# Re-ordering the hand-over from routed expert units to the second attention

## The chip, the cores and the metric

The kernel runs on one core of one Trainium2 chip. The metric is the device time of one execution in microseconds (us); less is better. A core has TensorE (matmuls, into PSUM), VectorE, ScalarE, GpSimd and SyncE (SP here), each with its own instruction list that it works through strictly in order. They meet only at semaphores. Transfers are issued by SP, ScalarE or GpSimd and are carried out by 16 DMA engines. In the profile the engines are called PE (and PEld for its weight loads), DVE, ACT, POOL and SP.

## The reference, cut to what matters

Sixteen sequences of 128 rows by 256 columns pass through two layers. What the change touches is the end of the first and the beginning of the second:

```python
# layer 0: mixture of experts, added to x
routed = sum over the two chosen experts of weight * expert(x)   # 16 experts
shared = sum over two shared experts of expert(x)
x = x + shared + routed
# layer 1: attention along the 256 columns, 16 query heads over 4 key heads, 8 wide
q = Wq @ layernorm(x) + bq;  q = q * cos + rotate_half(q) * sin
scores = q @ k.T / sqrt(8);  attn = softmax(scores);  out = Wo @ (attn @ v) + bo
x = x + out
# then a feed-forward whose three weights are made ternary:
scale = mean(abs(W)) + eps;  W_q = clip(round(W / scale), -1, 1) * scale
```

## The kernel before, in words

The kernel writes out one list, PIECES, of named pieces of work with numbers. Every engine walks the same list in order and does, of each piece, what its own table names. So the place of a piece in the list sets its place in every engine's instruction list at once. PSUM tiles are handed out in the order of the list too: the late expert units and the weight sums share a ring of four banks ("st"), the maxima, the queries of the second attention and the transposed maxima share a ring of three ("max"). TensorE fills a tile only after the tile that held the same bank before it has been emptied.

The experts run as 40 units (10 shared ones, 24 routed ones of two blocks each, 6 shared ones at the end: units 34 to 39). A unit is a piece "hidden" (gate and up products, ScalarE's gelu, VectorE's product), "split" (two half-precision parts), "down" (second product) and "evict". The list runs two units ahead: down i, hidden i+2, evict i, split i+2, and then what the table `among` puts after unit i. A shared unit's evict is VectorE's add of its result to the rows (L1790). A routed unit's result is stored to DRAM by SP.

Between units 33 and 39 the list weaves in what leads over to the second attention. "gather" n makes GpSimd issue four indirect transfers (L911) that bring back the two expert results of the two sequences of pair n; the buffer holds two pairs. "combine" t adds the weighted results to sequence t on VectorE (L1851) and takes statistics. "rows2" n lets GpSimd make the reciprocal root for pair n (L917, L919); VectorE normalises pairs 0 and 1, GpSimd all later ones (L584). "q1" t is the query product on TensorE with VectorE's rotation (L1873). "q1r" t splits a query into three bfloat16 parts in five operations (L569 to L579), on VectorE for the sequences in DVE_SPLITS and on GpSimd for the others; the same piece lets SP stack the parts of the first four sequences into the score operand by six transfers each (L758). "abs", "wsum" and "quant" belong to the ternary weights: ScalarE's sum of magnitudes (L1068), a small TensorE sum with VectorE's scale (L1804, L1808), and the ternary values by quarters (L1822, L1824); the last quarter of the third weight is followed by seven small constants (L1835 to L1842).

The second attention has 32 steps, 8 for each group of four sequences. In each step four "max" pieces score the maxima (two tiles each: TensorE, then two VectorE reductions, L1886). Three steps behind them come the scores "st" (ScalarE's exponentials, L1075) and the products with the values "pv". "msplit", "mt" and "stack" turn the maxima of two steps into rows of the score operand; "stack" is two GpSimd transfers (L936). `around(s)` puts other pieces behind the four maxima of step s: in step 1 the sums of sequences 4 to 7, in steps 3 to 5 their queries, in step 5 gathers 4 and 5, and, in steps 2 and 3, the four ternary quarters of the third weight.

Of the kernel before, what the change touches and what calls it, by code (L numbers as in the profile page):

```python
# [21 lines left out]
NG = B // GB  # L22
# [8 lines left out]
HD = P // H  # L31
# [64 lines left out]
DVE_SPLITS = (0, 1, 3)  # L96
# [51 lines left out]
def experts():  # L148
# [6 lines left out]
    among[LATE - 1] = [("gather", 0), ("abs", 2)]  # L155
    among[LATE] = [("wsum", 2)]
    among[LATE + 2] = [("combine", 0), ("combine", 1), ("rows2", 0), ("gather", 1)]
    among[LATE + 3] = [("q1", 0), ("q1", 1), ("q1r", 0), ("q1r", 1)]
    among[LATE + 4] = [("combine", 2), ("combine", 3), ("rows2", 1)]
# [11 lines left out]
    p += [("q1", 2), ("q1", 3), ("q1r", 2), ("q1r", 3), ("gather", 2), ("gather", 3)]  # L171
# [3 lines left out]
def around(s):  # L175
# [4 lines left out]
    if g == 0 and o in (2, 3):  # L180
        for k in range(2):
            side[2 + k] += [("quant", 2, 2 * (o - 2) + k)]
    if g + 1 < NG:
# [7 lines left out]
        if o == 3:  # L191
            side[0] += [("keys", g + 1)]
            side[1] += [("q1", t)]
            side[2] += [("q1r", t)]
            side[3] += [("q1", t + 1)]
        if o == 4:
            side[0] += [("q1r", t + 1)]
            side[1] += [("q1", t + 2)]
            side[2] += [("q1r", t + 2)]
            side[3] += [("q1", t + 3)]  # L200
        if o == 5:
            side[0] += [("q1r", t + 3)]
            side[3] += [("gather", 2 * g + 4), ("gather", 2 * g + 5)] if g + 2 < NG else []
# [176 lines left out]
def build(nc, a):  # L380
    with ExitStack() as ctx:  # L381
# [198 lines left out]

        def normalise_pair(eng, n):

            for t in (2 * n, 2 * n + 1):
                eng.tensor_scalar(xn3[:, t % GB, :], acc[:, t, :], mv[0][:, t, 0:1], rstd[0][:, t:t + 1], ALU.subtract, ALU.mult)\  # L584
                    .then_inc(ln_done[0], 1)
# [3 lines left out]
        def _(sp):  # L589
# [152 lines left out]
            def q1(n):  # L742
# [11 lines left out]
                if g == 0:  # L754

                    for r, term in enumerate((0, 1, 2, 0, 1, 0)):
                        at = 64 * i + HD * r
                        sp.dma_start(QS[0][at:at + HD, p, :, :].rearrange("r h k -> r (h k)"), qsplit[:, j, term, :])\  # L758
                            .then_inc(q_stacked[j], 16)
# [46 lines left out]
            does = dict(at=at, split_keys=split_keys, rowsin=first_routed_rows, raw=load_raw, down=down, evict=evict, keys=keys, q1r=q1, take=take,  # L806
# [158 lines left out]
        def _(act):  # L965
# [111 lines left out]

            def take(t):
# [29 lines left out]
            def hidden_hi(n):  # L1108
                e = n % EB
                act.wait_ge(*empty("gate4", n))  # L1110
                if e == 0 and n:
# [4 lines left out]
                        evict=evict, ct=ct, abs=magnitudes, st=st, take=take, xt4=xt4, ffn=ffn)  # L1116
# [887 lines left out]
```

## Time and profile before

| | us |
|---|---|
| median of 3 runs | 753.95 |
| lowest, highest of the 3 | 746.66, 762.02 |
| the profiled execution | 750.07 |
| its span, first to last instruction | 747.5 |
| TensorE, VectorE, ScalarE, GpSimd busy | 550.5, 472.4, 323.9, 263.3 |

The mean granted TensorE clock of that execution is 0.867 of full speed. A row of the page's slices gives it over time: it is at 9 tenths for most of the first 300 us and lower in the slices from there to some 400 us. The busy times are sums over the span, over stages with different limits; what a stage is limited by is read from the order of its instructions and from what each waited for. Times in the rows below are microseconds from the first instruction, "idle before" in brackets with the instruction that ended it.

### The profile page before, as it was taken

To read this page: it belongs to the slowest core of one execution; us is meant where nothing else is said; L and a number is where in the kernel's file an instruction comes from. 1 tells how busy PE (TensorE), PEld (TensorE's weight loads), DVE (VectorE), ACT (ScalarE), POOL (GpSimd) and SP (SyncE) were. 2 spreads that over 40 slices of the span, in tenths; PEclk is the share of its full clock that TensorE was granted. 3 is DMA by queue.
4 is the path that set the end of the run, shared out by engine and by line. 5 is a ranking of instruction groups with operands and counts; after the bars stand their busy time and mean duration, and the time that the engine had idled before them with its cause. 6 is when DMAs were issued, how large, how long until landed. Compare 5 with 4: busy or idle time off the path is not lost. (4 is left out here: it accounts for less than half of the span.)

```text
span 747.5 us, 11853 instructions
## 1 busy us (share of the span) xinstructions
PE 550.5 (74%) x4251; PEld 321.5 (43%) x4251; DVE 472.4 (63%) x1077; ACT 323.9 (43%) x486; POOL 263.3 (35%) x325
## 2 busy tenths in 40 slices
PE   2599999857887587752477775778775888767887
PEld 1277778744566465430132232234231343222454
DVE  2478475575568675477875986655874766880442
ACT  1023564524435656100124643444662547757622
POOL 3003666875300000335356146523533141021423
PEclk9899999976979989775577879679896999989999
DMA  9960521443346868146036104610025201101100
GB/s 262 304 168 29 180 68 43 114 126 115 90 91 142 201 136 232 29 71 118 3 68 119 33 23 83 131 21 17 31 52 110 33 15 38 21 15 34 33 29 28
DMA packets 92796, 64.60 MB, mean 86 GB/s; under 512 B 44081, under 2 KB 86723, under 8 KB 91779
## 3 DMA queue, kind: packets, MB, share of 16 engines
q1 hardware_dynamic: 88643, 55.17, 30.7%
q0 software_dynamic: 4096, 8.69, 4.5%
q8 instruction: 34, 0.56, 0.3%
q14 instruction: 23, 0.19, 0.1%
HBM read 31.00 MB, written 20.19 MB: 68 GB/s over the span
## 5 line engine op out<-in xcount | busy, mean ns | idle before, releaser
L1886 DVE TENSOR_REDUCE M<-ps 128x2 f32<-128x512 f32 x256 | 163.6, 682 | 64.0 <-PE ps L1128 63.3
L1075 ACT ACTIVATE RW<-ps 128x1024 f32<-128x1024 f32 x128 | 128.0, 1025 | 170.7 <-PE ps L1128 170.5
L1128 PE MATMUL ps<-RS 128*128 128x128 f16 (+3 forms) x912 | 92.1, 260 | 24.9 <-issue 14.0
L1128 PEld LDWEIGHTS ps<-RS 128*128 128x128 f16 (+1 forms) x912 | 78.6, 126 | 38.7 <-issue 22.8
L1128 PE MATMUL ps<-RW,Vs 128*32 128x256 f32 x1024 | 80.8, 441 | 9.1 <-ACT wqkvo L1087 7.7
L1128 PE MATMUL ps<-RS,RW 48*128 48x256 bf16 (+1 forms) x448 | 56.1, 301 | 23.7 <-DVE M L1886 18.4
L911 POOL DMA_INDIRECT RW<-expert_scratch,pos x32 | 31.1, 972 | 112.5 <-DMA expert_scratch<-RS 103.5
L1128 PE MATMUL ps<-tmp,xrow 48*128 48x256 bf16 x256 | 32.1, 337 | 38.8 <-DVE M L1886 31.1
L953 POOL TENSOR_TENSOR RS<-RS,RW 128x512 f16<-128x512 f32 x32 | 36.6, 1156 | 62.5 <-ACT RW L1113 62.5
L1128 PE MATMUL ps<-RW,RS 50*128 50x512 bf16 (+1 forms) x224 | 43.7, 380 | 14.3 <-DMA RW<-mrows 6.3
L1128 PEld LDWEIGHTS ps<-RS,RW 48*128 48x128 bf16 (+1 forms) x448 | 30.0, 102 | 50.9 <-DVE M L1886 25.7
L1128 PEld LDWEIGHTS ps<-RW,Vs 128*32 128x32 f32 x1024 | 29.2, 120 | 42.6 <-issue 18.0
L1472 DVE BATCH_NORM_STATS2 stats<-acc 128x6 f32<-128x256 f32 x64 | 24.0, 417 | 22.9 <-DMA acc<-in_x 22.0
L1044 ACT ACTIVATE RS<-RS,fac 128x256 f16<-128x256 f32 x40 | 20.3, 507 | 41.9 <-DVE RS L1753 41.7
L1128 PE MATMUL ps<-xrow,tmp 50*128 50x512 bf16 x128 | 28.9, 457 | 12.4 <-DMA xrow<-mrows 11.2
L1128 PEld LDWEIGHTS ps<-tmp,xrow 48*128 48x128 bf16 x256 | 10.1, 102 | 62.4 <-DVE M L1886 39.9
L1128 PE MATMUL ps<-RS,tern_gate 128*128 128x512 f16 x128 | 32.9, 380 | 5.3 <-DVE RS L1939 5.2
L1128 PE MATMUL ps<-RS,tern_up 128*128 128x512 f16 x128 | 33.7, 387 | 3.8 <-DVE RS L1930 3.8
L898 POOL DMA_INDIRECT sorted_scratch<-xrow,spot x32 | 32.7, 1023 | 8.8 <-issue 8.8
L890 POOL TENSOR_TENSOR RW<-tmp,RW 128x768 f16<-128x768 f32 x18 | 30.4, 1704 | 9.5 <-ACT RW L1021 9.3
L1939 DVE SCALAR_TENSOR_TENSOR RS<-ps,ffn_c,RS 128x512 f32<-128x512 f32 x32 | 23.2, 743 | 15.5 <-PE ps L1128 12.7
L1128 PE MATMUL ps<-RS,wqkvo 128*128 128x512 f32 x64 | 30.8, 630 | 1.3 <-ACT RS L970 1.3
(244 smaller groups left out, 970.0 us busy)
## 6 DMA issues: line engine op xcount, KB each, us to landing
expert_scratch<-RS SPq DMA_DIRECT2D x24, 256.0 KB, 2.8
RW<-in_wg SPq DMA_DIRECT2D x6, 384.0 KB, 6.2
RW<-in_wu SPq DMA_DIRECT2D x6, 384.0 KB, 6.1
RW<-in_w SPq DMA_DIRECT2D x3, 768.0 KB, 7.3
q_scratch<-RS SPq DMA_DIRECT2D x12, 192.0 KB, 2.7
acc<-in_x SPq DMA_DIRECT2D x4, 512.0 KB, 7.7
RS<-in_ctxT SPq DMA_DIRECT2D x8, 256.0 KB, 4.5
RS<-in_ctx SPq DMA_DIRECT2D x4, 512.0 KB, 5.5
```

The costliest lines, as they stand in the source:

```text
L890: pool.tensor_tensor(W_parts[:, experts, m, 1, :], scaled[:, h, :, :], W_parts[:, experts, m, 0, :], ALU.subtract)\
L898: pool.indirect_dma_start(xs, bass.IndirectOffsetOnAxis(spot[:, n:n + 1], 0), rows[:, t, :], None)\
L911: pool.indirect_dma_start(yk[:, t % GB, k, :], None, ys, bass.IndirectOffsetOnAxis(pos[:, 2 * t + k:2 * t + k + 1], 0))\
L953: pool.tensor_tensor(hlo[:, e, :], h_sb[:, e % 2, :], hhi[:, e, :], ALU.subtract).then_inc(h_lo, 1)
L1044: act.activation(yhi[:, i % 2, :], y_sb[:, i % 2, :], ACT.Copy, scale=fac[:, 4:5]).then_inc(y_hi, 1)
L1075: act.activation(PT[:, k, :, :].rearrange("p i k -> p (i k)"), tile("st", n, 2), ACT.Exp, scale=float(HD) ** -0.5)\
L1128: return pe.matmul(out, lhsT, rhs, start=first, stop=last)
L1472: dve.bn_stats(stats[n % 2][:, t, :], acc[:, t, :]).then_inc(ln_stats[n % 2], 1)
L1886: dve.tensor_reduce(M[:, 2 * p + kv // 2, at:at + 2], tile("smax", 2 * n + i).rearrange("p (a b) -> p a b", a=2), AX.X, ALU.max).then_inc( ...
L1939: dve.scalar_tensor_tensor(out=h_sb[:, e % 2, :], in0=tile("gate4", n), scalar=ffn_c[:, 1:2], in1=s_sb[:, e % 2, :], op0=ALU.mult, op1=ALU ...
```

## The change

Nothing that is computed changes; pieces change their places, and one its engine.

- Gathers 0 and 1 both stand behind unit 33; gather 1 stood behind the first normalised pair. Gathers 2 and 3 stand behind unit 37, ahead of queries 2 and 3; they stood behind them.
- The third weight's sum stands behind unit 35 instead of 34, with the first of its ternary quarters. The other three quarters move from steps 2 and 3 of the attention to steps 6 and 7.
- The sums of sequences 0 and 1 stand one unit sooner, behind unit 35; so do queries 0 and 1 and the sums of sequences 2 and 3. Queries 2 and 3 stand between units 38 and 39, no longer behind 39.
- Query 3 is split by GpSimd instead of VectorE.
- SP's stacking gets a piece of its own, q1s. The stack of query 1 is issued by ScalarE (piece q1a) behind unit 37; SP stacks queries 2 and 3 behind unit 39. In later groups q1s stands straight behind q1r.

```diff
-DVE_SPLITS = (0, 1, 3)
+DVE_SPLITS = (0, 1)
...
-    among[LATE - 1] = [("gather", 0), ("abs", 2)]
-    among[LATE] = [("wsum", 2)]
-    among[LATE + 2] = [("combine", 0), ("combine", 1), ("rows2", 0), ("gather", 1)]
-    among[LATE + 3] = [("q1", 0), ("q1", 1), ("q1r", 0), ("q1r", 1)]
-    among[LATE + 4] = [("combine", 2), ("combine", 3), ("rows2", 1)]
+    among[LATE - 1] = [("gather", 0), ("gather", 1), ("abs", 2)]
+    among[LATE + 1] = [("wsum", 2), ("quant", 2, 0), ("combine", 0), ("combine", 1), ("rows2", 0)]
+    among[LATE + 2] = [("q1", 0), ("q1", 1), ("q1r", 0), ("q1s", 0), ("q1r", 1)]
+    among[LATE + 3] = [("q1a", 1), ("combine", 2), ("combine", 3), ("rows2", 1), ("gather", 2), ("gather", 3)]
+    among[LATE + 4] = [("q1", 2), ("q1", 3), ("q1r", 2), ("q1r", 3)]
...
-    p += [("q1", 2), ("q1", 3), ("q1r", 2), ("q1r", 3), ("gather", 2), ("gather", 3)]
+    p += [("q1s", 2), ("q1s", 3)]
...
-    if g == 0 and o in (2, 3):
-        for k in range(2):
-            side[2 + k] += [("quant", 2, 2 * (o - 2) + k)]
+    if g == 0 and o in (6, 7):
+        side[1] += [("quant", 2, 1 if o == 6 else 3)]
+        if o == 6:
+            side[3] += [("quant", 2, 2)]
...
+        def stack_rows(eng, n, r, term):
+
+            i, p = n % 2, n // 2
+            at = 64 * i + HD * r
+            eng.dma_start(QS[0][at:at + HD, p, :, :].rearrange("r h k -> r (h k)"), qsplit[:, n, term, :]).then_inc(q_stacked[n], 16)
...
-                        at = 64 * i + HD * r
-                        sp.dma_start(QS[0][at:at + HD, p, :, :].rearrange("r h k -> r (h k)"), qsplit[:, j, term, :])\
-                            .then_inc(q_stacked[j], 16)
+                        stack_rows(sp, n, r, term)
...
+            def second_queries(n):
+
+                act.wait_ge(q_split[n % 2], n // 2 + 1)
+                for k in range(NG):
+                    act.wait_ge(xd_stored[k], 16)
+                for r, term in enumerate((0, 1, 2, 0, 1, 0)):
+                    stack_rows(act, n, r, term)
```

LATE is 34, the first of the last six shared units; among[LATE + 1] is what follows unit 35.

## Rows read from the trace of the kernel before

**Rows 1.** Windows: length; PE, PEld, DVE, ACT, POOL busy; granted clock; DMA share; GB/s.

```profile
300.00:304.00 4.00, 3.59 (x10) 1.56 (x10) 0.99 (x5) 0.19 (x1) 3.09 (x4) 0.50 0.32 88
...
345.00:349.00 4.00, 0.00 (x0) 0.00 (x0) 0.45 (x1) 0.00 (x0) 1.04 (x2) 0.50 0.74 110
...
358.66:379.73 21.07, 11.61 (x66) 4.70 (x66) 17.33 (x37) 4.27 (x5) 8.01 (x11) 0.62 0.04 10
...
402.48:415.77 13.29, 10.50 (x121) 3.89 (x117) 10.69 (x20) 8.63 (x11) 3.98 (x5) 0.89 0.40 78
```

**Rows 2.** Timeline of TensorE, weight sum to unit 37: start, us, operation, [idle before].

```profile
298.73 0.35 PE L1128 MATMUL ps<-wsum,ones_f 128*128 128x1 f32 x2 [2.56 <-ACT tern_down L1068]
300.41 0.80 PE L1128 MATMUL ps<-RW,RS 128*128 128x256 f16 x3 [1.33 <-DVE acc L1790]
...
304.19 2.74 PE L1128 MATMUL ps<-RS,RW 128*128 128x256 f16 x12
```

**Rows 3.** Timeline of VectorE, unit 34 to the sum of pair 2.

```profile
299.57 0.74 DVE L1790 SCALAR_TENSOR_TENSOR acc<-ps,fac,acc 128x512 f32<-128x512 f32 x1
...
308.03 0.48 DVE L1777 SCALAR_TENSOR_TENSOR RS<-RS,fac 128x256 f16<-128x256 f32 x1
...
312.02 1.00 DVE L1851 SCALAR_TENSOR_TENSOR acc<-RW,topw,acc 128x256 f32<-128x256 f32 x2
...
325.34 1.00 DVE L1851 SCALAR_TENSOR_TENSOR acc<-RW,topw,acc 128x256 f32<-128x256 f32 x2
...
329.54 0.73 DVE L584 TENSOR_SCALAR RS<-acc,mv,rstd 128x256 f32<-128x256 f32 x2 [1.16 <-POOL rstd L919]
...
333.89 0.88 DVE L1873 SCALAR_TENSOR_TENSOR RS<-ps,bq,rope 128x256 f32<-128x256 f32 x2 [0.83 <-PE ps L1128]
...
337.34 1.28 DVE L1886 TENSOR_REDUCE M<-ps 128x2 f32<-128x512 f32 x2
...
348.55 1.00 DVE L1851 SCALAR_TENSOR_TENSOR acc<-RW,topw,acc 128x256 f32<-128x256 f32 x2 [4.10 <-DMA RW<-expert_scratch,pos]
```

**Rows 4.** Timeline of GpSimd: gather 0's fourth issue, query 2's split, gather 2, pair 2's root.

```profile
303.22 0.95 POOL L911 DMA_INDIRECT RW<-expert_scratch,pos  x1 [0.30 <-issue]
...
333.13 0.72 POOL L569 TENSOR_TENSOR RS<-RS 128x256 f32<-128x256 f32 x1 [3.63 <-DVE RS L1873]
...
336.52 1.06 POOL L911 DMA_INDIRECT RW<-expert_scratch,pos  x1 [0.16 <-issue]
...
352.89 0.22 POOL L917 TENSOR_SCALAR var<-mv 128x2 f32<-128x2 f32 x1 [6.54 <-DVE mv L1858]
```

**Rows 5.** Timeline of VectorE: ternary quarters of the third weight in steps 2 to 4.

```profile
363.34 0.48 DVE L1822 TENSOR_SCALAR RS<-wqkvo,half 128x512 f16<-128x512 f32 x1
...
364.52 1.28 DVE L1886 TENSOR_REDUCE M<-ps 128x2 f32<-128x512 f32 x2
...
377.06 0.47 DVE L1822 TENSOR_SCALAR RS<-wqkvo,half 128x512 f16<-128x512 f32 x1
...
379.73 1.28 DVE L1886 TENSOR_REDUCE M<-ps 128x2 f32<-128x512 f32 x2
```

**Rows 6.** Windows of 1 us at the end of gather 0, columns as in the first group.

```profile
305.00:306.00 1.00, 1.00 (x7) 0.73 (x5) 0.00 (x0) 0.31 (x1) 0.00 (x0) 0.50 0.31 98
306.00:307.00 1.00, 1.00 (x7) 0.69 (x6) 0.03 (x1) 0.25 (x1) 0.00 (x0) 0.50 0.00 0
```

**Rows 7.** Line 911, all gathers: ns min/median/max, first and last start.

```profile
L911 POOL DMA_INDIRECT RW<-expert_scratch,pos x32: 942/953/1187, 299.4 to 484.0; - x32
```

**Rows 8.** Timeline of SP's queue: the stacking transfers.

```profile
321.97 22.25 SPq L758 DMA_DIRECT2D xrow<-RS  x24
```

**Rows 9.** Timeline of ScalarE: the first exponential of the second attention.

```profile
366.42 1.02 ACT L1075 ACTIVATE RW<-ps 128x1024 f32<-128x1024 f32 x1 [47.22 <-PE ps L1128]
```

**Rows 10.** Timeline of TensorE: value products in steps 5 and 6.

```profile
402.21 1.93 PE L1128 MATMUL ps<-RW,Vs 128*32 128x256 f32 x16
...
406.67 1.07 PE L1128 MATMUL ps<-RW,Vs 128*32 128x256 f32 x16
```

More of the change, by code:

```diff
@@ L193, in around @@
             side[1] += [("q1", t)]
-            side[2] += [("q1r", t)]
+            side[2] += [("q1r", t), ("q1s", t)]
             side[3] += [("q1", t + 1)]
         if o == 4:
-            side[0] += [("q1r", t + 1)]
+            side[0] += [("q1r", t + 1), ("q1s", t + 1)]
             side[1] += [("q1", t + 2)]
-            side[2] += [("q1r", t + 2)]
+            side[2] += [("q1r", t + 2), ("q1s", t + 2)]
             side[3] += [("q1", t + 3)]
         if o == 5:
-            side[0] += [("q1r", t + 3)]
+            side[0] += [("q1r", t + 3), ("q1s", t + 3)]
             side[3] += [("gather", 2 * g + 4), ("gather", 2 * g + 5)] if g + 2 < NG else []
@@ L804, in down4 @@
                 sp.dma_start(a["out"][GB * g:GB * g + GB].rearrange("b s d -> s b d"), acc[:, GB * g:GB * g + GB, :]).then_inc(stored, 16)
-            does = dict(at=at, split_keys=split_keys, rowsin=first_routed_rows, raw=load_raw, down=down, evict=evict, keys=keys, q1r=q1, take=take,
+            does = dict(at=at, split_keys=split_keys, rowsin=first_routed_rows, raw=load_raw, down=down, evict=evict, keys=keys, q1s=q1, take=take,
                         inv=inverses, down4s=down4)
@@ L1115, in _ @@
             does = dict(xt=xt, q=q, s=s, at=at, rows1=rows1, xt2=xt2, route=route, high=high, hidden=hidden, split=split,
-                        evict=evict, ct=ct, abs=magnitudes, st=st, take=take, xt4=xt4, ffn=ffn)
+                        evict=evict, ct=ct, abs=magnitudes, q1a=second_queries, st=st, take=take, xt4=xt4, ffn=ffn)
             for what, *n in PIECES:
```

## The prediction

> **What bounds it now.** I first read the table of stages and looked for a stretch in which nothing computes. From 345 to 349 us TensorE's idle is whole and VectorE works 0.45 us of 4, while the DMA engines are 0.74 busy; from 300 to 304 TensorE is busy, but at a granted clock of 0.50, its low level (1.2 GHz) [rows 1]. Then I followed the engines in order of time through the hand-over from the last expert units to the second attention, and asked of each late instruction what it had waited for.
>
> Two holes stand there. On TensorE the matmul for the weight sum idles 2.56 us for ScalarE, and the down product of unit 35 another 1.33 us for VectorE's add of unit 34 (299.57 + 0.74); so unit 37's hidden product starts at 304.19 [rows 2, 3]. The cause of the second wait is the ring of four PSUM banks: tile n must wait until tile n-4 is emptied, and the weight sum's tile ahead of unit 35 shifts which tile that is. On VectorE, the first maxima begin at 337.34 and five pairs follow without a gap, then the sum of pair 2 idles 4.10 us for its gather [rows 3]. That gather was issued only at 336.52, behind query 2's split on the same queue [rows 4]. Everything after hangs on VectorE's and TensorE's in-order lists, so a microsecond gained here should reach the end unless a later wait takes it back.
>
> **The change, part by part.**
>
> *The weight sum moves one unit down.* Without its tile, unit 35's down product needs the bank that unit 35's own up tile left, which is long free, and runs at about 296.2, where TensorE now goes idle (298.73 - 2.56). Unit 37's gate tile then follows unit 34's down tile and waits for 300.31 [rows 2, 3]. It starts near 300.4, not 304.19: **-3.8 us**. Its own 2.74 us at the low clock I leave as they are; at full clock it would be half, so the bounds are -3.8 and -5.2. VectorE's split of unit 37, at 308.03 with the next operation possible at 308.4, then leaves VectorE free at 304.7 [rows 3].
>
> *Ahead of the first sum now stand the weight sum's three one-column operations and a ternary quarter.* A quarter is 1.18 us (363.34 to 364.52); the seven constants behind the last one are 2.67 - 1.18 = 1.5 us, so three such are 0.6 [rows 5]. VectorE reaches the sum of pair 0 at 306.5. Its gather is the same as before: the fourth issue starts at 303.22 and the DMA engines fall silent at 306.0 [rows 4, 6]. So the wait is near 0; its bounds are 0 and 5 us (the gather of pair 2 landed 7.0 us after its fourth issue, 336.52 + 4 x 1.25, under other traffic, this one in 1.8). I take 0, since the queue carries nothing else in this stretch. The sum starts at 306.5 instead of 312.02: **-5.5 us**. Gather 1 is issued straight behind (four at 0.95, with 0.3 between them [rows 7]), ends at 309.5 on GpSimd, just as the pair's statistics (3.0 us after the sum starts) ask GpSimd for the reciprocal root: its cost is hidden with no slack, at most 0.5 us.
>
> *The same chain, reshuffled.* From the first sum to the second (325.34) is 13.3 us. Unit 39's product, add and split now come behind the two queries, unit 38's add leaves: 1.5 us against 0.7, +0.8. From the second normalisation (329.54) TensorE's queries are read last at 333.89, +4.35. Now unit 39's down product stands behind them: unit 35's took 304.19 - 300.41 = 3.8 us at the low clock, 1.9 at full, and 0.7 of add follow [rows 2, 3]. So the first maxima come 7.0 to 8.9 us after the second normalisation, against 7.8 now. VectorE's split of query 3, some 2.5 us up to 337.34, goes to GpSimd and is what pays for this. I take 7.3: -0.5. The first maxima begin at 337.34 - 5.5 + 0.8 - 0.5 = 332.1.
>
> *ScalarE's six query transfers.* SP issues 24 in 22.25 us, 0.6 us each where it does not wait [rows 8]. This trace has no DMA issued by ScalarE; 0.6 us is the nearest row, 1.3 (an indirect one of GpSimd with its gap) the upper bound: 4 to 8 us. ScalarE idles 47.22 us there, until the first exponential of the second attention at 366.42 [rows 9], and the rows are wanted at 332. Started after unit 39's split (as now the second sum, 13.3 us after the first: about 320), they land by 329 even at the upper bound. SP is freed of six issues, and stacks queries 2 and 3 some 16 us ahead of their use. Cost 0, gain 0; transfers later than 332 would hold up the first maxima by as much.
>
> *Gathers 2 and 3 ahead of the splits of queries 2 and 3.* GpSimd starts them once the second root is done, near 325, instead of 336.52; eight take 10 us. Even at the old 12.0 us from first issue to use (336.52 to 348.55) pair 2 is there at 337, and VectorE, after five pairs of maxima (7.1 us), asks at 339.2 [rows 3, 4]. The stall goes: **-4.1 us**; bounds -2.0 and -4.1. Late next is GpSimd itself: gathers until 335.1, two splits at 3.4 us (333.13 to 336.52) until 341.9, while the sums of pair 2 ask it 4.3 us after they begin (352.89 - 348.55), at 343.5. Covered by 1.6 us; were it gone, what is late is pair 2's normalisation and behind it the first row maxima's transfer.
>
> *Ternary quarters.* They leave steps 2 and 3: four quarters and the constants, 6.2 us of VectorE. There it is not always the last to arrive: TensorE's chain of scores and queries at the low clock keeps part. Bounds 2.7 (the last quarter and constants, when TensorE had already filled the bank) and 6.2; I take 4.0. Three and the constants, 5.0 us, return in steps 6 and 7, where VectorE is busy 10.69 of 13.29 us; its holes can hide 2.6 at most, and the holes next to the moved pieces, an estimate, less than 1 [rows 1, 5]. Cost 2.4 to 5.0, I take 4.0: net 0, bounds -3.8 and +2.3.
>
> **Sum:** -5.2 at the first maxima, -4.1 for the stall, 0 for the quarters: **-9.3 us**. The profiled execution took 750.07 (span 747.5), 3.9 under the median 753.95 of three runs that lie 15 us apart. The sum gives 740.8 on the one and 744.7 on the other; I take 743 between them.
>
> **A rule against the change.** Twelve gathers move beside other VectorE work, the last eight beside normalisation, adds and query products. In the trace all 32 take 942 to 1187 ns, whatever VectorE does beside them [rows 7]. I therefore leave them at 0.95. The Trainium skill ("SBUF — State Buffer", SBUF: two separate sides) says that a GpSimd-issued DMA cannot write its descriptors while VectorE holds the shared port pair in a two-port mode; in its section on the bandwidth-pool intuition one of 620 ns takes about 3100 ns so. By that factor of five, as an estimate, eight gathers would need 40 us and the time would be near 771.
>
> **Rivals.**
> 1. *GpSimd's queue becomes the bound (slower).* The gathers now stand before the splits, pair 2's and 3's roots and the first row-maxima transfer, all on that one queue. It decides when eight gathers last so long that the 1.6 us of cover and the 9.3 us gain are both eaten: 0.95 + 10.9 / 8 = 2.3 us each. At 3 us each it gives 743 + 16.4 - 1.6 = 758. The longest gather seen is 1.19 us, which speaks against it. 6%; the Trainium skill's page on SBUF, named above, is all that speaks for it.
> 2. *TensorE's clock stays low in steps 6 and 7.* There it is granted 0.89, and a value product takes 1.07 us; just before, at the low level, 1.93 [rows 1, 10]. The quarters put holes of about 1.2 us into TensorE's work. All of TensorE's 10.50 us there are 9.3 at full clock and 18.7 at half; of the 8.2 more, its 2.8 idle us hide a third: +5.4 at most, and I take +4, since the clock would not be low throughout. This gives 747. For it: every stretch here in which TensorE waits much is at 0.5 to 0.6. 20%.
> 3. *The clock rises instead.* Steps 2 and 3 without quarters: TensorE's 11.61 us at 0.62 would be 7.2 at full clock, 4.4 less; with as much again in steps 4 and 5, an estimate, up to -8 more, 735. For it speaks that the gaps close; against it, that TensorE waits for every maximum anyway. 15%.
> 4. *Not what it says: no gain.* The gather lands late in its new place, or the bank order is not the cause, and each saved wait turns up at the next bank: 750 to 754. 9%.
> The forecast itself, 737 to 747, has 50%.
>
> **Numbers.** A difference of 2% (15 us) is about what a measurement of this kernel can tell from no change, so faster means below 738.9 and slower above 769.0. The forecast lies in between; rival 3 and the low edge of the forecast make faster 20%. Rival 1 and a draw from the upper end of runs that spread by 15 us make slower 6%. The range 732 to 756 takes in rivals 2 and 3, most of 4, and the bounds of the gathers and quarters; rival 1's cases and the farthest ends stay out.
>
> **What would show it.** Right, if in the new trace unit 37's hidden product starts near 300.4 with no weight-sum wait before unit 35; the first sum near 306.5; first maxima near 332; no DMA wait before pair 2's sum, near 339; gathers at 0.95 us. Wrong, if the first sum waits for its gather, if the first scores wait for ScalarE's transfers, if GpSimd's splits end after pair 2's sums, or if steps 6 and 7 grow by more than 5 us.

## The result, and the profile after

The changed kernel took 741.39 us, the median of 4 runs (739.11 to 745.78), beside 751.44 for the kernel before, also 4 runs (746.66 to 762.02). The ratio is **0.9877, 95% interval 0.9831 to 0.9922**: 5.9 to 12.7 us less, by the interval; the forecast was -9.3 and 743. The ratio is taken from the fast runs alone, those within 1.5% of the fastest run of their kernel, and 762.02 is not one of them.

| | before | after |
|---|---|---|
| profiled execution, us | 750.07 | 745.78 |
| its span, us | 747.5 | 744.0 |
| mean granted TensorE clock | 0.867 | 0.875 |
| VectorE's add of unit 34 starts at | 299.57 | 302.08 |
| from that add to the end of the span | 447.9 | 441.9 |

The two spans differ by 3.5 us only, and one has to look before the change to see why. Up to its add of unit 34 VectorE runs the same list in every kernel of this study, and yet that add lies anywhere from 296.62 to 304.05 us in the twelve profiled executions. The one of the changed kernel was 2.5 us late there. So below every time is a **distance from the add of unit 34**; absolute times of two traces are not compared.

First VectorE of the changed kernel, by its timeline (start, us, operation, [idle before <- what ended it]); it answers to [rows 3]. The change shifts line numbers: L1803 here is L1790 before, L1864 is L1851, L1899 is L1886, L1141 is L1128, L916 is L911.

```profile
302.08 0.74 DVE L1803 SCALAR_TENSOR_TENSOR acc<-ps,fac,acc 128x512 f32<-128x512 f32 x1
...
307.62 0.72 DVE L1835 TENSOR_SCALAR RS<-wqkvo,half 128x512 f16<-128x512 f32 x1
...
309.95 1.00 DVE L1864 SCALAR_TENSOR_TENSOR acc<-RW,topw,acc 128x256 f32<-128x256 f32 x2 [0.82 <-DMA RW<-expert_scratch,pos]
...
324.02 1.00 DVE L1864 SCALAR_TENSOR_TENSOR acc<-RW,topw,acc 128x256 f32<-128x256 f32 x2
...
334.94 0.75 DVE L1803 SCALAR_TENSOR_TENSOR acc<-ps,fac,acc 128x512 f32<-128x512 f32 x1 [1.45 <-PE ps L1141]
335.60 2.63 DVE L1899 TENSOR_REDUCE M<-ps 128x2 f32<-128x512 f32 x4
...
342.52 1.28 DVE L1864 SCALAR_TENSOR_TENSOR acc<-RW,topw,acc 128x256 f32<-128x256 f32 x2
...
384.85 1.29 DVE L1899 TENSOR_REDUCE M<-ps 128x2 f32<-128x512 f32 x2 [5.23 <-PE ps L1141]
```

The first sum stands 7.87 us behind the add (12.45 before) and now waits 0.82 us for its gather. The first maxima stand at 33.52 (37.77). The sum of pair 2, whose bracket held 4.10 us of gather in [rows 3], has no bracket any more and stands at 40.44 (48.98). The last line is a wait to remember: 5.23 us in step 5.

TensorE in the same trace, which answers to [rows 2].

```profile
299.04 0.49 PE L1141 MATMUL ps<-RW,RS 128*128 128x256 f16 x3
...
302.97 2.72 PE L1141 MATMUL ps<-RS,RW 128*128 128x256 f16 x12 [1.76 <-DVE acc L1803]
305.48 0.42 PE L1141 MATMUL ps<-wsum,ones_f 128*128 128x1 f32 x2
307.01 0.82 PE L1141 MATMUL ps<-RW,RS 128*128 128x256 f16 x6 [1.11 <-DVE acc L1803]
...
321.00 1.48 PE L1141 MATMUL ps<-RS,RW 128*128 128x256 f16 x12
...
335.14 0.39 PE L1141 MATMUL ps<-tmp,xrow 48*128 48x256 bf16 x4 [0.24 <-issue]
...
383.78 0.61 PE L1141 MATMUL ps<-xrow,tmp 50*128 50x512 bf16 x2 [5.25 <-DMA xrow<-mrows]
```

Unit 35's down product (299.04) now runs ahead of the add of unit 34, and unit 37's hidden product starts 0.89 us behind that add's start; before it was 4.62 (304.19 - 299.57). But the weight sum's tile is still in the ring: it now makes unit 36's down product (307.01) wait for unit 35's add. The last line names the wait of step 5: the transfer of the row maxima, issued by GpSimd.

GpSimd in the same trace, which answers to [rows 4], and its gathers' line, to [rows 7].

```profile
338.20 0.74 POOL L570 TENSOR_TENSOR RS<-RS 128x256 f32<-128x256 f32 x1
...
344.13 0.67 POOL L580 TENSOR_TENSOR RS<-RS 128x256 bf16<-128x256 f32 x1
...
347.13 0.22 POOL L922 TENSOR_SCALAR var<-mv 128x2 f32<-128x2 f32 x1 [2.32 <-DVE mv L1871]
...
378.38 1.20 POOL L941 DMA_DIRECT2D xrow<-mrows  x2
```

```profile
L916 POOL DMA_INDIRECT RW<-expert_scratch,pos x32: 942/953/1095, 303.3 to 478.6; - x32
```

The eight gathers of pairs 2 and 3 end at 338.2, the two splits run straight behind them, and GpSimd then waits 2.32 us for pair 2's statistics: that bracket is the cover that was left.

The stretches that answer to [rows 1], by the table of windows (length; PE, PEld, DVE, ACT, POOL busy; granted clock; DMA share; GB/s): steps 2 and 3 together, then step 5, then steps 6 and 7.

```profile
352.90:368.36 15.46, 9.41 (x52) 3.67 (x56) 11.87 (x22) 4.09 (x4) 6.90 (x10) 0.61 0.19 32
377.55:390.84 13.29, 7.15 (x60) 2.39 (x64) 6.25 (x13) 4.03 (x5) 10.80 (x16) 0.63 0.81 139
390.84:408.28 17.44, 12.53 (x125) 4.38 (x121) 14.90 (x34) 9.39 (x11) 3.07 (x4) 0.79 0.23 47
```

Steps 2 and 3 lost 5.61 us (21.07 to 15.46) and with them 5.46 us of VectorE's work. Steps 6 and 7 grew from 13.29 to 17.44, and the granted clock there fell from 0.89 to 0.79.

The start of each step of the second attention (eight maxima a step), as its distance from the add of unit 34, and how much earlier it is than before:

| step | 0 | 2 | 5 | 6 | 7 | 8 | 9 | 13 | 24 | 31 |
|---|---|---|---|---|---|---|---|---|---|---|
| before | 37.77 | 59.09 | 90.82 | 102.91 | 110.00 | 116.20 | 122.52 | 160.52 | 301.05 | 365.91 |
| after | 33.52 | 50.82 | 75.47 | 88.76 | 98.46 | 106.20 | 114.58 | 152.57 | 293.21 | 359.37 |
| earlier by | 4.3 | 8.3 | **15.4** | 14.2 | 11.5 | 10.0 | **7.9** | 8.0 | 7.8 | 6.5 |

The last row sums it up: 8.3 us are won by step 2, 15.4 stand at step 5, and half of it is given back up to step 9. From there on the lead holds, but for 1.3 us between steps 24 and 31.

### The profile page after: what moved, and what is told of

The parts are those of the page before. It is cut to its first block and busy times, and to the rows that moved or that the text cites. A ratio compares the mean times of both kernels' runs of the same rounds, so it can differ in the third digit from the quotient of the medians.

```text
span 744.0 us, 11855 instructions
## 1 busy us (share of the span) xinstructions
PE 547.4 (74%) x4251; PEld 319.4 (43%) x4251; DVE 469.7 (63%) x1072; ACT 324.1 (44%) x486; POOL 265.8 (36%) x330
## 5 line engine op out<-in xcount | busy, mean ns | idle before, releaser
L1899 DVE TENSOR_REDUCE M<-ps 128x2 f32<-128x512 f32 x256 | 163.7, 683 | 69.0 <-PE ps L1141 68.0
L1141 PE MATMUL ps<-RS 128*128 128x128 f16 (+3 forms) x912 | 92.9, 262 | 26.4 <-issue 15.6
L1141 PEld LDWEIGHTS ps<-RS 128*128 128x128 f16 (+1 forms) x912 | 79.8, 127 | 40.1 <-issue 24.4
L1141 PE MATMUL ps<-RW,Vs 128*32 128x256 f32 x1024 | 80.8, 441 | 8.1 <-ACT wqkvo L1100 7.1
L1141 PE MATMUL ps<-RS,RW 48*128 48x256 bf16 (+1 forms) x448 | 57.9, 309 | 25.6 <-DVE M L1899 19.3
L916 POOL DMA_INDIRECT RW<-expert_scratch,pos x32 | 30.9, 966 | 117.5 <-DMA expert_scratch<-RS 108.4
L1141 PE MATMUL ps<-tmp,xrow 48*128 48x256 bf16 x256 | 30.8, 324 | 35.9 <-DVE M L1899 30.2
L1141 PE MATMUL ps<-RW,RS 50*128 50x512 bf16 (+1 forms) x224 | 42.6, 371 | 16.1 <-DMA RW<-mrows 8.5
L1141 PEld LDWEIGHTS ps<-RS,RW 48*128 48x128 bf16 (+1 forms) x448 | 30.7, 104 | 53.2 <-DVE M L1899 26.7
L1141 PEld LDWEIGHTS ps<-RW,Vs 128*32 128x32 f32 x1024 | 29.2, 120 | 41.1 <-issue 18.4
L1141 PE MATMUL ps<-xrow,tmp 50*128 50x512 bf16 x128 | 29.5, 469 | 14.6 <-DMA xrow<-mrows 13.8
L1141 PE MATMUL ps<-RS,tern_gate 128*128 128x512 f16 x128 | 32.9, 379 | 5.3 <-DVE RS L1952 5.2
L1141 PE MATMUL ps<-RS,tern_up 128*128 128x512 f16 x128 | 33.0, 380 | 4.1 <-DVE RS L1943 4.1
L1141 PEld LDWEIGHTS ps<-tmp,xrow 48*128 48x128 bf16 x256 | 9.7, 100 | 59.3 <-DVE M L1899 41.3
L1952 DVE SCALAR_TENSOR_TENSOR RS<-ps,ffn_c,RS 128x512 f32<-128x512 f32 x32 | 23.2, 744 | 15.4 <-PE ps L1141 12.7
L1141 PE MATMUL ps<-RS,wqkvo 128*128 128x512 f32 x64 | 30.6, 626 | 1.3 <-ACT RS L975 1.3
```

The costliest lines, as they stand in the source:

```text
L916: pool.indirect_dma_start(yk[:, t % GB, k, :], None, ys, bass.IndirectOffsetOnAxis(pos[:, 2 * t + k:2 * t + k + 1], 0))\
L1141: return pe.matmul(out, lhsT, rhs, start=first, stop=last)
L1899: dve.tensor_reduce(M[:, 2 * p + kv // 2, at:at + 2], tile("smax", 2 * n + i).rearrange("p (a b) -> p a b", a=2), AX.X, ALU.max).then_inc( ...
L1952: dve.scalar_tensor_tensor(out=h_sb[:, e % 2, :], in0=tile("gate4", n), scalar=ffn_c[:, 1:2], in1=s_sb[:, e % 2, :], op0=ALU.mult, op1=ALU ...
```

## The experiments

Distances are again counted from the add of unit 34. Ratios are to runs of the kernel before that were taken beside it; most intervals reach 0.4 to 0.7% to either side, so neighbouring ratios are often not told apart, and the distances have to help. A distance comes from one execution, though. Up to the first maxima it repeats to 0.7 us where the pieces are the same (33.52 in the changed kernel, 34.15, 33.55, 33.63 and 33.88 in experiments 3, 5, 6 and 9; experiment 4 is the exception). Behind them it repeats less well: steps 6 to 8 hold the same pieces in the kernel before and in experiments 1 and 2, and took 19.61, 22.43 and 18.42 us. There a distance shows a cause only where the gap is larger than that.

**1. The weight sum alone, in the kernel before.**

```diff
-    among[LATE] = [("wsum", 2)]
+    among[LATE + 1] = [("wsum", 2)]
```

> The kernel before with one edit: the third weight's sum stands behind unit 35 instead of 34. Distances are taken from VectorE's add of unit 34; before, the sum of pair 0 starts 12.45 us behind it and the first maxima 37.77. Bank theory: unit 37's hidden product no longer stands behind two waits, so the sum of pair 0 starts 8.6 us behind the add and the first maxima 34.0; the stall at pair 2 stays near 4.1; the time is 3.8 us less, a ratio near 0.995. Rival (the wait turns up at the next bank): 12 and 37.5, ratio 1.000.

Ratio 0.9942 [0.9902, 0.9982]. TensorE and VectorE of this kernel:

```profile
303.20 0.43 PE L1128 MATMUL ps<-wsum,ones_f 128*128 128x1 f32 x2
304.74 1.44 PE L1128 MATMUL ps<-RW,RS 128*128 128x256 f16 x6 [1.11 <-DVE acc L1790]
```

```profile
299.80 0.74 DVE L1790 SCALAR_TENSOR_TENSOR acc<-ps,fac,acc 128x512 f32<-128x512 f32 x1
...
303.85 0.74 DVE L1790 SCALAR_TENSOR_TENSOR acc<-ps,fac,acc 128x512 f32<-128x512 f32 x1
...
309.18 0.74 DVE L1790 SCALAR_TENSOR_TENSOR acc<-ps,fac,acc 128x512 f32<-128x512 f32 x1
...
310.24 1.00 DVE L1851 SCALAR_TENSOR_TENSOR acc<-RW,topw,acc 128x256 f32<-128x256 f32 x2
```

The adds of units 34, 35 and 36 and the first sum. Unit 35's add stands 4.05 us behind unit 34's instead of 7.80: the -3.8 of the prediction. Unit 36's is 9.38 behind instead of 11.39, so only 2.0 us is left there: the tile now delays unit 36's down product (304.74), and unit 38's hidden product took 2.77 us instead of 2.26. The first sum stands at 10.44 (8.6 was expected) and the first maxima at 35.29 (34.0 was expected), 2.5 us earlier than before. The bank is the cause of the wait, as the theory has it; the gain that arrives is smaller than the wait removed.

In this execution that gain is gone again by step 8. The wait for the row maxima in step 5 is longer than before (4.08 us there), and steps 6 and 7 run at a clock of 0.64 (before 0.89):

```profile
393.73 0.61 PE L1128 MATMUL ps<-xrow,tmp 50*128 50x512 bf16 x2 [6.24 <-DMA xrow<-mrows]
```

Step 9 stands at 123.39, 0.9 us later than before. That the gain reaches the end is shown by the ratio, from 12 runs, and not by this trace.

**2. The gathers alone, in the kernel before.**

```diff
-    among[LATE + 4] = [("combine", 2), ("combine", 3), ("rows2", 1)]
+    among[LATE + 4] = [("combine", 2), ("combine", 3), ("rows2", 1), ("gather", 2), ("gather", 3)]
...
-    p += [("q1", 2), ("q1", 3), ("q1r", 2), ("q1r", 3), ("gather", 2), ("gather", 3)]
+    p += [("q1", 2), ("q1", 3), ("q1r", 2), ("q1r", 3)]
```

> The kernel before with one edit: gathers 2 and 3 stand behind the second normalised pair, ahead of queries 2 and 3. Theory: the first maxima stay 37.8 us behind unit 34's add, and the sum of pair 2 no longer waits, so it starts 44.9 us behind the add instead of 48.98; the time is 4.1 us less, ratio near 0.9945. Rival (the gathers land late, or GpSimd's queue now holds up pair 2's root): a wait of 2 us or more stays before or behind that sum and the ratio is 0.997 or more.

Ratio 0.9951 [0.9908, 0.9994]. From the first maxima to the sum of pair 2 it is 7.02 us (11.21 before), and VectorE has no wait there:

```profile
339.99 1.28 DVE L1886 TENSOR_REDUCE M<-ps 128x2 f32<-128x512 f32 x2
...
347.01 1.00 DVE L1851 SCALAR_TENSOR_TENSOR acc<-RW,topw,acc 128x256 f32<-128x256 f32 x2
```

That is -4.2, the stall whole. The first maxima themselves stand at 35.95, where 37.8 was expected. Of the 1.8 us, 0.75 is there already at unit 36's add (10.64 behind unit 34's, before 11.39), ahead of the first moved piece, so it belongs to the execution and not to the edit; another 0.6 comes from VectorE's split of query 3, which took 1.92 us instead of 2.54 now that GpSimd issues gathers beside it and splits nothing. The two parts' point estimates, -0.6% and -0.5%, together make -1.1%, about the whole change's -1.2%.

**3. The quarters back in steps 2 and 3, in the changed kernel.**

```diff
-    if g == 0 and o in (6, 7):
-        side[1] += [("quant", 2, 1 if o == 6 else 3)]
-        if o == 6:
-            side[3] += [("quant", 2, 2)]
+    if g == 0 and o in (2, 3):
+        side[3] += [("quant", 2, 1 if o == 2 else 3)]
+        if o == 3:
+            side[2] += [("quant", 2, 2)]
```

> The changed kernel with quarters 1 to 3 of the third weight back in steps 2 and 3 (one in step 2, two in step 3). Theory (moving them is worth nothing in sum): the same time as the changed kernel, ratio to before 0.988 with 0.003 either way; steps 2 to 5 take 4 to 5 us more than in the changed kernel, steps 6 to 9 five to six less. Rival (quarters are dear where VectorE is the bound and TensorE's clock is high): some 4 us faster than the changed kernel, ratio near 0.983.

Ratio 0.9894 [0.9837, 0.9951]. Step 2 to step 5 takes 29.48 us (24.65 in the changed kernel), step 6 to step 9 18.43 (25.82). Step 9 stands at 112.49 and step 13 at 150.47, that is 2.1 us *earlier* than with the quarters in steps 6 and 7. So by the traces that move is worth nothing at best, as predicted (the ratios do not tell the two kernels apart), but both its terms are larger than predicted: 4.8 us won, 7.4 lost. Steps 6 to 8 ran here at a clock of 1.00.

**4. SP issues query 1's transfers, in the changed kernel.**

```diff
-    among[LATE + 3] = [("q1a", 1), ("combine", 2), ...
+    among[LATE + 3] = [("q1s", 1), ("combine", 2), ...
```

> The changed kernel with the six transfers of query 1 issued by SP, in the place where ScalarE issues them. Theory: ScalarE's part is worth nothing, because the rows are there well before the first maxima; those start 33.5 us behind unit 34's add as in the changed kernel, and the ratio to before is 0.988. Rival (one queue would deliver too late): the first maxima come 1 to 3 us later, ratio 0.990 to 0.992.

Ratio 0.9900 [0.9833, 0.9967]; first maxima at 37.45. The ratio is the rival's, and the first maxima are 3.9 us later than in the changed kernel where the rival gave 1 to 3, but not for its reason. TensorE of this kernel:

```profile
305.75 2.43 PE L1141 MATMUL ps<-RS,RW 128*128 128x256 f16 x12
...
320.02 2.74 PE L1141 MATMUL ps<-RS,RW 128*128 128x256 f16 x12
...
336.44 0.61 PE L1141 MATMUL ps<-tmp,xrow 48*128 48x256 bf16 x4
```

and its window that answers to the hidden product of unit 39, with that of the changed kernel behind it:

```profile
320.00:324.00 4.00, 4.00 (x19) 2.49 (x18) 1.64 (x5) 1.22 (x3) 0.00 (x0) 0.50 0.60 72
```

```profile
320.00:324.00 4.00, 3.13 (x24) 2.11 (x23) 3.83 (x10) 1.07 (x2) 0.00 (x0) 1.00 0.34 60
```

The first score product (336.44) waits for no transfer. What cost the time is that TensorE ran at 0.50 where the changed kernel's trace shows 1.00: unit 39's hidden product took 2.74 us instead of 1.48, and VectorE waited 2.33 and 2.81 us for it and for what follows. The edit did not set that clock off: unit 38's hidden product (305.75) already took 2.43 us instead of 1.47, and query 1's split, which its transfers have to wait for, ends at 320.48, when unit 39's product has begun. Nor does it take an edit: up to unit 37 experiment 6 runs the changed kernel's list, and that unit's product took 1.47 us there and 2.72 in the changed kernel. So the late maxima belong to this one execution, and why its clock fell otherwise is **open**. The times of the two kernels are not told apart. What the experiment does show is that the transfers, on either queue, were not waited for.

**5. The quarters in step 5, in the changed kernel.** There VectorE waits 5.23 us anyway (the last line of its timeline above).

```diff
-    if g == 0 and o in (6, 7):
-        side[1] += [("quant", 2, 1 if o == 6 else 3)]
-        if o == 6:
-            side[3] += [("quant", 2, 2)]
...
-            side[0] += [("q1r", t + 3), ("q1s", t + 3)]
+            side[0] += [("q1r", t + 3), ("q1s", t + 3)] + [("quant", 2, k) for k in range(1, QUARTERS) if g == 0]
```

> The changed kernel with quarters 1 to 3 moved once more, from steps 6 and 7 to step 5 behind query 7's rotation, where VectorE idles 5.23 us because the scores wait for a row-maxima transfer. Theory (a quarter costs nothing in a hole, and nearly its full length where VectorE is the bound): their 5.0 us go into the hole, steps 5 to 6 stay at 13.3 us, steps 6 to 9 fall from 25.8 to 18.4 as with the quarters in steps 2 and 3, and the ratio to before is near 0.979. Rival (quarters cost little anywhere, the clock makes the difference): ratio 0.986 or more.

Ratio 0.9846 [0.9776, 0.9915]. Step 5 takes 14.56 us (13.29), steps 6 to 8 take 18.43 (25.82); step 9 stands at 108.68, 5.9 us earlier than in the changed kernel. Steps 6 to 8 do what the theory said; step 5 does not stay at 13.3, and the ratio's interval holds both forecasts. Beside GpSimd's splits a quarter's second operation is longer than elsewhere (0.75 us in the third experiment's first two quarters):

```profile
380.56 0.48 DVE L1831 TENSOR_SCALAR RS<-wqkvo,half 128x512 f16<-128x512 f32 x1
381.08 1.09 DVE L1833 SCALAR_TENSOR_TENSOR tern_down<-wqkvo,half,RS 128x512 f16<-128x512 f32 x1
```

**6. Row maxima ahead of the other pieces of a step, in the changed kernel.** Each even step's stack of row maxima, the piece that GpSimd transfers, goes ahead of the split or gathers that stood before it.

```diff
-            p += side[n]
             if n == 2 and s % 2 == 0 and 0 < s <= STEPS:
                 p += [("stack", s // 2 - 1)]
+            p += side[n]
```

> The changed kernel with GpSimd's transfer of the row maxima ahead of the query split that stands in the same place, in every group. Theory (the scores wait because that transfer is queued behind a split of 3.1 us that itself waits for VectorE): it is issued 4.6 us sooner in each of three groups, the waits of 5.25, 7.75 and 8.39 us shrink by as much, and the time falls by 14 us against the changed kernel, ratio near 0.969. Rival (the transfer lands late because of other traffic, whenever it is issued): under 5 us, ratio 0.981 or more.

Ratio 0.9933 [0.9895, 0.9971]: a clear miss. The wait aimed at did go: step 5 takes 8.40 us instead of 13.29, and TensorE's waits for the row maxima fall from 22.3 us to 4.6 over the whole kernel. But step 7 takes 10.37 (7.74), since its row maxima now wait behind gathers 4 and 5 (the first line below); step 9 is only 1.1 us earlier than in the changed kernel. And in the next group others are late at the same places (the other two):

```profile
395.58 0.61 PE L1141 MATMUL ps<-xrow,tmp 50*128 50x512 bf16 x2 [2.76 <-DMA xrow<-mrows]
...
465.94 2.04 PE L1141 MATMUL ps<-RS,wo 128*128 128x256 f32 x4 [6.41 <-POOL RS L933]
...
479.90 2.21 PE L1153 MATMUL ps<-ident,RW 128*128 128x128 f32 x8 [5.35 <-DVE RW L1498]
```

In the changed kernel one wait stands in that place of the next group, of 7.75 us at 463.38 for the row maxima; here two, of 6.41 and 5.35, for GpSimd's products, which hang on the reciprocals' way through DRAM, and for what follows them. The wait moved on.

**7. The quarters in the hand-over, in the changed kernel.** Out of steps 6 and 7, one behind the sums of each pair there and one ahead of queries 2 and 3.

```diff
-    among[LATE + 1] = [("wsum", 2), ("quant", 2, 0), ("combine", 0), ("combine", 1), ("rows2", 0)]
+    among[LATE + 1] = [("wsum", 2), ("quant", 2, 0), ("combine", 0), ("combine", 1), ("quant", 2, 1), ("rows2", 0)]
...
-    among[LATE + 3] = [("q1a", 1), ("combine", 2), ("combine", 3), ("rows2", 1), ...
-    among[LATE + 4] = [("q1", 2), ("q1", 3), ("q1r", 2), ("q1r", 3)]
+    among[LATE + 3] = [("q1a", 1), ("combine", 2), ("combine", 3), ("quant", 2, 2), ("rows2", 1), ...
+    among[LATE + 4] = [("quant", 2, 3), ("q1", 2), ("q1", 3), ("q1r", 2), ("q1r", 3)]
...
-    if g == 0 and o in (6, 7):
-        side[1] += [("quant", 2, 1 if o == 6 else 3)]
-        if o == 6:
-            side[3] += [("quant", 2, 2)]
```

> The changed kernel with quarters 1 to 3 in VectorE's short waits of the hand-over: one ahead of each of the two normalisations (waits of 1.27 and 1.13 us for GpSimd's root), the last with its constants ahead of queries 2 and 3 (waits of 1.25 and 1.45 us for TensorE). Theory: the first maxima come at most 1 us later, steps 6 to 9 fall from 25.8 to 18.4 us, ratio near 0.980. Rival (what is put in delays GpSimd's or TensorE's next work by its own length): the first maxima come 4 us later and the ratio is 0.985 or more.

Ratio 0.9834 [0.9765, 0.9903]. First maxima at 34.37: three quarters cost 0.85 us there, where VectorE waits for GpSimd's root and TensorE's queries. Steps 6 to 8 take 18.43 us, as the theory said. Step 9 stands at 109.57, 5.0 earlier than in the changed kernel.

**8. Both, 6 and 7 together.**

```diff
         among, and steps 6 and 7: as in the seventh experiment
-            p += side[n]
             if n == 2 and s % 2 == 0 and 0 < s <= STEPS:
                 p += [("stack", s // 2 - 1)]
+            p += side[n]
```

> The two last edits together: row maxima ahead of the split, and the quarters in the hand-over. Theory: both gains add, since they lie in different stretches: 14 and 6.5 us under the changed kernel, ratio near 0.961. Rival: without the long wait VectorE and TensorE meet the next bound in steps 5 and 6, and half of it is lost, ratio 0.972.

Ratio 0.9883 [0.9822, 0.9944]; theory and rival both missed. Step 5 takes 9.22 us, but step 7 takes 11.53 (6.20 in the seventh experiment) and waits 3.32 us for its row maxima behind the gathers; step 9 is at 113.81, 4.2 *later* than in the seventh.

**9. Unread work on GpSimd, in the changed kernel.** Behind gather 3 stand five additions of 128x768, whose result nobody reads.

```diff
+                if n == 3:
+                    ...
+                    for k in range(5):
+                        pool.tensor_tensor(ksplit..., raw[:, 0:768], raw[:, 768:1536], ALU.add).then_inc(k_step, 1)
+                        ...
```

> The changed kernel with five additions of 128 x 768 numbers on GpSimd behind gather 3, whose result nobody reads: some 1.7 us each, 8.8 us together, ahead of the splits of queries 2 and 3. Theory (GpSimd's queue is covered by 2.3 us in the changed kernel's trace and is the next bound): pair 2's root and the first row-maxima transfer come 6.5 us later; the first maxima and the sum of pair 2 do not move, step 4 starts 5 to 6.5 us later, ratio to before near 0.996. Rival (GpSimd is far from the path, as its 36% busy share suggests): nothing moves by more than 2 us, ratio 0.988 to 0.990.

Ratio 1.0049 [1.0007, 1.0092], against 0.9877 without it: about 13 us by the ratios, 10.8 at step 9 of the traces, for 9.45 us of filler. GpSimd, VectorE and TensorE of this kernel:

```profile
333.10 9.45 POOL L924 TENSOR_TENSOR ksplit<-wqkvo 128x768 bf16<-128x768 f32 x5
342.63 0.89 POOL L570 TENSOR_TENSOR RS<-RS 128x256 f32<-128x256 f32 x1
...
356.64 1.40 POOL L950 DMA_DIRECT2D xrow<-mrows  x2
```

```profile
333.28 1.29 DVE L1908 TENSOR_REDUCE M<-ps 128x2 f32<-128x512 f32 x2 [0.17 <-PE ps L1150]
...
337.39 3.50 DVE L1873 SCALAR_TENSOR_TENSOR acc<-RW,topw,acc 128x256 f32<-128x256 f32 x2
```

```profile
363.11 0.61 PE L1150 MATMUL ps<-xrow,tmp 50*128 50x512 bf16 x2 [5.59 <-DMA xrow<-mrows]
```

The first maxima do not move (33.89), step 2 is 3.7 us late and step 4 10.0 us, and what waits is just what the prediction named as late next: the first row maxima's transfer. So GpSimd's queue is the next bound, with about 2 us of cover. Step 4 is later than the 5 to 6.5 us expected for a further reason: the transfer is issued 5.5 us later behind the add (60.02 instead of 54.51), and then its two parts land 3.0 and 5.6 us behind their issue instead of 2.4 and 2.0. From 358 to 360 us, behind the issue in both traces (356.64 here, 356.59 in the changed kernel's), the DMA engines' share is 0.64 here and 0.10 there: SP's loads of keys, issued up to 355.11 there, are issued up to 359.75 here, beside that transfer.

VectorE's sums beside the filler were held as well: 3.50 us instead of 1.00. That makes step 2 late, but not step 4, ahead of which VectorE waits 5.37 us for the scores. The Trainium skill ("SBUF — State Buffer", SBUF: two separate sides) has a rule that bears on this: a VectorE operation with two SBUF inputs and a GpSimd operation that reads SBUF take turns on an exclusive port pair, the later one waiting for the whole of the other. The trace agrees in size: one addition of 9.45 / 5 = 1.89 us is longer than the two sums together, and they lost 2.50; the reductions, which read PSUM, kept their 1.29 us for two (333.28).

**10. Row maxima and gathers re-ordered in group 0 alone, on the seventh.** Only the stack of step 4 goes ahead, and gathers 4 and 5 go from step 5 to step 6, behind the stack there.

```diff
-            side[3] += [("gather", 2 * g + 4), ("gather", 2 * g + 5)] if g + 2 < NG else []
+            side[3] += [("gather", 2 * g + 4), ("gather", 2 * g + 5)] if 0 < g < NG - 2 else []
+        if o == 6 and g == 0:
+            side[3] += [("gather", 4), ("gather", 5)]
...
+            if n == 2 and s == 4:
+                p += [("stack", 1)]
             p += side[n]
-            if n == 2 and s % 2 == 0 and 0 < s <= STEPS:
+            if n == 2 and s % 2 == 0 and 0 < s <= STEPS and s != 4:
```

> The kernel with the quarters in the hand-over, and in the first group alone the row-maxima transfer of steps 2 and 3 ahead of query 6's split, and gathers 4 and 5 behind the next such transfer instead of ahead of it. Theory (the gain of the transfer was lost again in the first group to gathers 4 and 5 on the same queue, and in the later groups to the chain of reciprocals): steps 5 to 6 fall from 14.5 to 9.5 us, steps 6 to 8 stay at 12.1, and the ratio to before is 0.977. Rival (another wait takes its place, as in the run with the transfer ahead in all groups): step 8 is not sooner than with the quarters alone, ratio 0.983 or more.

Ratio **0.9820 [0.9763, 0.9877]**, median 737.29 of 6. Step 5 takes 8.92 us, steps 6 and 7 together 13.29 at a clock of 0.90 (12.1 was expected; the seventh has 12.11 at 1.00):

```profile
377.23 0.39 PE L1141 MATMUL ps<-xrow,tmp 50*128 50x512 bf16 x2 [1.79 <-DMA xrow<-mrows]
```

```profile
374.46:383.38 8.92, 6.04 (x60) 2.19 (x64) 6.18 (x13) 4.00 (x5) 3.67 (x7) 0.77 0.66 132
383.38:396.67 13.29, 10.43 (x121) 3.91 (x117) 10.73 (x20) 8.62 (x11) 8.01 (x9) 0.90 0.46 98
```

The 5.25 us wait for the row maxima is 1.79, and nothing is late behind it: step 9 stands at 106.31 and step 13 at 144.30, both 8.3 us earlier than in the changed kernel, and step 9 is 3.3 earlier than in the seventh. It beats the kernel before clearly. Against the changed kernel its interval still overlaps, so the time alone does not tell them apart; the distances do, in one execution of each.

## Why the prediction was right, point by point

- **The weight sum (-3.8).** Right, in place and size: 0.89 us behind the add of unit 34 against 0.83 predicted (300.4 - 299.57), and alone in experiment 1 as well. What the prediction did not follow was the tile itself, which holds up the next unit; experiment 1 shows 1.7 of the 3.75 us lost again there, 1.11 of it the wait for unit 35's add and 0.5 a slower product of unit 38.
- **The first sum (-5.5).** Measured -4.58 (12.45 to 7.87). The wait taken as 0, with bounds 0 and 5, was 0.82 us; that is the miss, and the first of the prediction's own signs of being wrong. The gather did not land more slowly: its fourth issue ended at 308.10 and the sum began 1.85 us later, against 1.8 in the prediction. It was issued later, the first of its four 1.27 us behind the add instead of 0.14 ahead of it. In all ten kernels with the weight sum behind unit 35 that issue stands 0.93 to 1.75 us behind the add, in the two others 0.06 to 0.14 ahead; why, no run shows.
- **The first maxima (-5.2).** Measured -4.25. From the first sum on the chain lost 0.33 us against 0.3 predicted, in the predicted parts: +0.75 up to the second sum and -0.40 behind the second normalisation, against +0.8 and -0.5. The miss is the first sum's.
- **ScalarE's transfers (0).** Nobody waits for them in the changed kernel, nor for SP's in experiment 4. They cost 0.62 us each, 1.46 the first, against 0.6 to 1.3 as bounds.
- **The stall (-4.1).** Right: gone whole, here and alone in experiment 2. Also right was what is late next: GpSimd, with 2.32 us of cover instead of 1.6.
- **The quarters (-4.0, then +4.0, net 0).** The net came out, +0.3 from step 2 to step 9, but in part by luck. Steps 2 and 3 lost 5.61 us; 4.0 was taken, with 6.2 as the upper bound. Steps 6 and 7 grew by 4.15, as VectorE's work there did (10.69 to 14.90): the +4.0. The rest lies in three steps that hold no quarter in either kernel. Step 5 grew by 1.20. Step 4 was 1.47 shorter at a higher clock, and step 8 was 2.06 longer at a lower one:

```profile
379.73:390.39 10.66, 8.36 (x51) 3.69 (x55) 6.93 (x14) 4.13 (x5) 5.09 (x10) 0.68 0.37 76
368.36:377.55 9.19, 7.98 (x69) 3.40 (x73) 6.95 (x14) 4.40 (x5) 5.58 (x10) 0.87 0.40 92
```

```profile
415.77:422.09 6.32, 4.75 (x65) 1.91 (x61) 5.70 (x11) 4.41 (x6) 1.18 (x2) 1.00 0.24 31
408.28:416.66 8.38, 7.40 (x65) 2.35 (x61) 5.73 (x11) 4.13 (x5) 1.18 (x2) 0.59 0.28 37
```

These are steps 4 and 8, each before and after. The same steps in the other kernels tell luck from cause (us, with the granted clock in brackets):

| kernel | quarters 1 to 3 in | steps 2, 3 | step 4 | steps 6, 7 | step 8 |
|---|---|---|---|---|---|
| before | steps 2, 3 | 21.07 | 10.66 | 13.29 (0.89) | 6.32 (1.00) |
| experiment 1 | steps 2, 3 | 21.07 | 8.97 | 16.12 (0.64) | 6.31 (1.00) |
| experiment 2 | steps 2, 3 | 21.08 | 10.51 | 12.11 (1.00) | 6.31 (1.00) |
| experiment 3 | steps 2, 3 | 20.15 | 9.33 | 12.11 (1.00) | 6.32 (1.00) |
| changed | steps 6, 7 | 15.46 | 9.19 | 17.44 (0.79) | 8.38 (0.59) |
| experiment 4 | steps 6, 7 | 15.46 | 10.53 | 17.67 (0.69) | 9.00 (0.59) |
| experiment 5 | step 5 | 15.62 | 8.98 | 12.11 (1.00) | 6.32 (1.00) |
| experiment 7 | the hand-over | 16.19 | 8.98 | 12.11 (1.00) | 6.32 (1.00) |

Step 4 takes 9 to 10.7 us wherever the quarters stand, so its 1.47 us are luck. Step 8 follows the quarters: experiments 6 and 9, which have them in steps 6 and 7 too, took 9.01 and 9.00 us (clocks 0.56 and 0.60). Without them only experiment 8, where step 7 waits for its row maxima, was as slow (9.00 at 0.57). Before the clock fell TensorE had waited for VectorE, behind the last quarter and the constants; later it is at the low level (a value product takes 1.93 us instead of 1.07):

```profile
406.22 0.39 PE L1141 MATMUL ps<-tmp,xrow 48*128 48x256 bf16 x4 [1.88 <-DVE M L1899]
...
412.06 1.93 PE L1141 MATMUL ps<-RW,Vs 128*32 128x256 f32 x16
```

So the returned quarters cost more than their own length, and the part that was not in the sum is this step 8. Experiment 3 finds both terms again with the quarters alone (4.8 and 7.4). A reading was off as well, without weight: the seven constants take 1.2 us and not 1.5, since the last quarter's second operation took 1.04 us instead of 0.75.

- **The sum (-9.3).** -4.25 at the first maxima, another -4.3 up to the sum of pair 2 (48.98 to 40.44, -8.54 in all), +0.3 for the quarters and +0.3 in small rests: -7.9 at step 9. By the profiled executions -6.0 reaches the end of the span; the interval of the ratio says -5.9 to -12.7.

Of the rivals, **the first** (GpSimd's queue) has a real mechanism, which experiment 9 sets off, but no cause here: the gathers took 942 to 1095 ns. The Trainium skill ("SBUF — State Buffer", SBUF: two separate sides) has the rule behind this rival, that a GpSimd-issued DMA cannot write its descriptors while VectorE runs in a two-port mode. It did not show in these gathers; whether VectorE ran in such a mode beside them no run shows. **The second** (the clock low in steps 6 and 7) came true in part, and one step later than it said: 0.79 instead of 0.89 in steps 6 and 7, where the +4.15 is no more than VectorE's own work, and then +2.06 on top in step 8. With the quarters elsewhere the same steps run at 1.00 in experiments 3, 5 and 7. Its remark that every stretch in which TensorE waits much is at 0.5 to 0.6 is too broad: step 5 before had TensorE busy 7.13 of 12.09 us at 0.70. **The third** did not show where it was put: the clock of steps 2 and 3 stayed at 0.61, and step 4's 0.87 is luck by the table above. **The fourth** is refuted by experiments 1 and 2, whose intervals both lie below 1; for experiment 1 the interval alone says so, since its trace ends where the one before does.

**Open** is why TensorE's clock differs from one execution to the next over the same pieces: in the hand-over (experiment 4), and in steps 6 and 7 (0.89 before, 0.64 and 1.00 in experiments 1 and 2).

## What to carry to other kernels

Compare two traces by distances from the last common instruction, and write down the lead at every step: a lead that rises to 15.4 and falls to 7.9 says where to work, while the two end times hide it. A lead read from one execution of each is only as sure as that stretch repeats: a further trace of another kernel with the same pieces there tells luck from cause. Work without a due time goes into a hole that the trace names (5.23 us in step 5, or the waits of the hand-over), and a removed wait is followed to the next in line before it is counted. An order that helps in one place is not made a rule for all of them: "row maxima first" gained 4.9 us in step 5 and gave 2.6 back in steps 6 to 8, until gathers and stack were set right for that one group.

## What the runs showed of the hardware

- Two VectorE sums with SBUF inputs took 1.00 us alone, 1.28 beside GpSimd's query splits and 3.50 beside its 128x768 additions.
- The twelve matmuls of one hidden product took 2.74 us at a granted clock of 0.50 and 1.48 at 1.00, in traces of two kernels that differ by one query's transfers.
- Step 8 of the second attention took 6.32 us at a granted clock of 1.00 and 8.38 at 0.59, with the same pieces and 65 recorded matmuls in both; ahead of the fall TensorE had waited 1.88 us for VectorE.
- Two transfers of row maxima landed 2.4 and 2.0 us behind their issue, and 3.0 and 5.6 beside SP's loads of keys.
- VectorE's same list ahead of the change ends anywhere in 7.4 us (296.62 to 304.05) from one execution to the next.
